# Three score banks, one value bank, the extras a round later, and the mixing matrix scaled on ScalarE

**Profile.** The page is one execution under the profiler, slowest core; times in us unless marked ns, Lnnn a source line. Parts: engine busy times, 40 slices in busy tenths (PEclk is TensorE's granted clock), DMA queues, the critical chain, the costliest instruction groups (busy, mean ns, idle before and its releaser), DMA issues.

```text
span 2939.7 us, 70386 instructions
## 1 busy us (share of the span) xinstructions
PE 2530.0 (86%) x21633; PEld 2285.2 (78%) x21634; DVE 1871.6 (64%) x5996; ACT 1484.1 (50%) x4076; POOL 1625.7 (55%) x1788
## 2 busy tenths in 40 slices
PE   0121799999999999999999999992999999999998
PEld 0011788888888888888888888881888888888887
DVE  6873878888878887877878878775333333333332
ACT  0122666666666666666666666664333333333333
POOL 1377456666566666666656666633444444444444
PEclk9999999999999999999999999995999999999999
DMA  3221000000000000000000000007222222222222
GB/s 104 81 66 48 4 17 23 14 23 17 16 21 16 23 17 17 20 17 22 18 16 21 17 19 21 11 20 248 33 36 38 36 36 37 36 36 37 35 37 31
DMA packets 124242, 101.68 MB, mean 35 GB/s; under 512 B 48387, under 2 KB 113136, under 8 KB 123872
## 3 DMA queue, kind: packets, MB, share of 16 engines
q0 software_dynamic: 42032, 41.71, 8.6%
q1 hardware_dynamic: 81968, 56.83, 6.8%
HBM read 59.15 MB, written 39.05 MB: 33 GB/s over the span
## 4 chain that ended last, share of the span: by engine, by line
PE 57%; DVE 17%; issue 10%; POOL 10%; SPq 3%; DMA 2%; ACT 2%; POOLq 0%; DVEq 0%; ACTq 0%
PE bank L1106 16%; PE bank L1122 9%; PE bank L969 9%; PE bank L980 6%; PE bank L994 4%; PE bank L947 3%; PE bank L1004 3%; PE bank L1115 3%; DVE nmax L1275 3%; DVE wz L1284 3%; SPq L433 3%; POOL n L650 3%; POOL xs L574 3%; DVE qh L1251 2%; DVE oh L1345 1%
## 5 line engine op out<-in xcount | busy, mean ns | idle before, releaser
L969 PE MATMUL bank<-kT,qh 128*120 128x262 f32 x4320 | 732.1, 300 | 49.2 <-ACT prob L805 22.2
L980 PE MATMUL bank<-wz,prob 121*88 121x120 f32 x5184 | 667.4, 264 | 0.5 <-DVE wz L1284 0.4
L969 PEld LDWEIGHTS bank<-kT,qh 128*120 128x120 f32 x4320 | 568.8, 183 | 120.4 <-issue 110.8
L814 ACT ACTIVATE pT<-bank 88x360 f32<-88x360 f32 (+1 forms) x864 | 400.5, 464 | 453.5 <-PE bank L980 450.3
L980 PEld LDWEIGHTS bank<-wz,prob 121*88 121x88 f32 x5184 | 593.8, 156 | 1.3 <-DVE wz L1284 1.3
L1275 DVE TENSOR_REDUCE nmax<-bank 120x1 f32<-120x262 f32 x864 | 365.7, 423 | 252.9 <-PE bank L969 241.5
L613 POOL TENSOR_TENSOR q_full<-qs,late 128x840 f32<-128x840 f32 (+1 forms) x256 | 403.2, 1597 | 183.4 <-DVE qh L1251 155.0
L805 ACT ACTIVATE prob<-bank,nmax 120x262 f32<-120x262 f32 x864 | 408.6, 473 | 116.6 <-DVE nmax L1275 109.6
L1106 PE MATMUL bank<-wgu,x_hi 128*128 x1242 | 464.7, 428 | 1.6 <-DVE x_lo L1477 1.4
L1284 DVE TENSOR_SCALAR wz<-late,rz 128x120 f32<-128x120 f32 x864 | 427.8, 495 | 30.8 <-DVE rz L1279 0.3
L1483 DVE TENSOR_TENSOR hh<-sg,bank 128x256 f32<-128x256 f32 x414 | 174.4, 421 | 402.8 <-ACT sg L887 402.8
(11 more groups left out here) (180 smaller groups left out, 3506.8 us busy)
## 6 DMA issues: line engine op xcount, KB each, us to landing
xe<-x SPq DMA_DIRECT2D x32, 281.2 KB
wgu<-WgT SPq DMA_DIRECT2D x8, 768.0 KB, 12.2
wgu<-WuT SPq DMA_DIRECT2D x8, 768.0 KB, 13.9
wd<-WdT SPq DMA_DIRECT2D x1, 4608.0 KB, 28.4
x_in<-xs SPq DMA_DIRECT2D x32, 133.4 KB
x_res<-xs SPq DMA_DIRECT2D x32, 132.0 KB
out<-hres SPq DMA_DIRECT2D x32, 132.0 KB
n_rows<-n SPq DMA_DIRECT2D x32, 132.0 KB
```

Source lines behind the costliest of these rows:

```text
L814: nc.scalar.activation(pT[:, :, :, QT * r:QT * r + n], bank[2 + at][0:TILE, 0:3 * H * n].rearrange("p (t h q) -> p t h q", t=3, h=H), ACT. ...
L969: ins = pe.matmul(bank[side(odd, r)][0:ROWS, 0:KEEP], qh[:, q, ROWS * r:ROWS * r + ROWS], kT[:, (4 * odd + k) * KEEP:(4 * odd + k + 1) * K ...
L980: ins = pe.matmul(bank[2 + at][0:TILE, H * n * t:H * n * (t + 1)].rearrange("p (h q) -> p h q", h=H), prob[0:ROWS + 1, (b * RT + r) % P_RI ...
```

**Starting point.**

| what | value |
|---|---|
| time, median of 3 runs | 2943.68 us (2941.89 to 2944.49) |
| the profiled execution's own time | 2941.59 us |
| its span in the profile | 2939.7 us |
| busy share of the span | PE 86%, VectorE 64%, GpSimd 55%, ScalarE 50% |
| busy in the 100 us from 1000 us (attention) | PE 95.61, VectorE 81.68, ScalarE 65.27, GpSimd 62.42 us |
| busy in the 800 us from 2100 us (experts) | PE 800.00, VectorE 255.13, ScalarE 292.14, GpSimd 380.18 us |
| granted TensorE clock in both stretches | 1.00 of full speed |

**Task.**

```python
x_kept = top_k(layernorm(x) . w)                      # 375 -> 262 tokens
q, k, v = qkv(layernorm(x_kept))                      # 12 heads of 16
attn = einsum('bhnm,hg->bgnm', q @ k.T, w_l) + b_l    # heads mixed before
attn = softmax(attn, axis=-1)
attn = einsum('bhnm,hg->bgnm', attn, w_w) + b_w       # heads mixed after
h = x_kept + (attn @ v) @ w_proj + b_proj
out = h + top-2-of-8 experts(layernorm(h))
```

**Change tried.** Scores go round three PSUM banks (0, 1, 5) in place of two, and TensorE waits for the exponential of three rounds before in place of two. Both halves of the values share bank 4, so that a half waits until the half before it has been copied out. The copy of the scaled mixing matrix moves from VectorE to ScalarE, behind the exponential of the next round. The n2 transposes, the routing and the positions come one round later (15, 17, 22 become 16, 18, 23), as does the rounding of the third query group (24, 25 become 25, 26); the fourth group's slots are written in another way and stay where they were.

```diff
--- before.py
+++ after.py
@@ -387,10 +387,11 @@
 
 
 
-        PROJ, N2T, ROUTE, POS = 8, 15, 17, 22
+        PROJ, N2T, ROUTE, POS = 8, 16, 18, 23
         HN, HNT, QQ, KK, VV = 0, 1, 3, 5, 10
 
         AV = (18, 4)
+        VALUES_OUT = (22, 7)
 
         def lagging(b, r, lag, prev, this):
 
@@ -398,19 +399,23 @@
                 return [(b, r - lag)] if this else []
             return [(b - 1, r - lag + RT)] if prev else []
 
-        def side(odd, r, lag=0):
-
-            return (odd + r - lag) % 2
-
-
-
-        HALF_SLOTS = {(0, 0): 11, (0, 1): 12, (1, 0): 15, (1, 1): 16, (2, 0): 24, (2, 1): 25, (3, 0): 0, (3, 1): 7}
-        assert all(HALF_SLOTS[g, j] >= GT * (g + 1) for g in range(NG - 1) for j in range(2))
+
+        SCORES, TURNED, VALUES = (0, 1, 5), (2, 3), 4
+
+        def score_bank(r):
+            return bank[SCORES[r % 3]]
+
+        def turned_bank(b, r):
+            return bank[TURNED[(b * RT + r) % 2]]
+
+
+        HALF_SLOTS = {(0, 0): 11, (0, 1): 12, (1, 0): 15, (1, 1): 16, (2, 0): 25, (2, 1): 26, (3, 0): RT, (3, 1): RT + 7}
+        assert all(HALF_SLOTS[g, j] >= min(RT, GT * (g + 1)) for g in range(NG) for j in range(2))
 
         def halves(b, r, behind, nxt, this, prev):
 
-            return [(b + 1 if g < NG - 1 else b, g, j) for (g, j), at in HALF_SLOTS.items()
-                    if at + behind == r and (nxt if g < NG - 1 else this and prev)]
+            own = [(b, g, j) for (g, j), at in HALF_SLOTS.items() if at + behind == r + RT and this and prev]
+            return own + [(b + 1, g, j) for (g, j), at in HALF_SLOTS.items() if at + behind == r and nxt]
 
         def value_steps(b, r, prev, this):
 
@@ -419,7 +424,7 @@
 
         def values_over(b, r, prev, this):
 
-            return [(bb, p) for bb, p, have in ((b, 0, this), (b - 1, 1, prev)) if have and r == AV[p] + QUADS]
+            return [(bb, p) for bb, p, have in ((b, 0, this), (b - 1, 1, prev)) if have and r == VALUES_OUT[p]]
 
 
         @block.sync
@@ -799,20 +804,25 @@
                 wait(act, s_psum, (b - 1) * RT + GT * g + tiles_of(g))
                 nc.scalar.activation(qh[:, 2 * j, g * GW:g * GW + n], q_full[:, g % 2, j, 0:n], ACT.Copy).then_inc(qh_hi, 1)
 
-            def exp_out(b, r, at):
+            def exp_out(b, r):
                 act.wait_ge(max_done, b * RT + r + 1)
                 wait(act, t_psum, b * RT + r - P_RING + 1)
-                nc.scalar.activation(prob[0:ROWS, (b * RT + r) % P_RING, 0:KEEP], bank[at][0:ROWS, 0:KEEP], ACT.Exp,
+                nc.scalar.activation(prob[0:ROWS, (b * RT + r) % P_RING, 0:KEEP], score_bank(r)[0:ROWS, 0:KEEP], ACT.Exp,
                                      bias=nmax[0:ROWS, r:r + 1], accum_out=zsum[0:ROWS, r:r + 1]).then_inc(exp_done, 1)
 
-            def p_out(b, r, at):
+            def mix_scaled(b, r):
+                act.wait_ge(rz_ready, b * RT + r + 1)
+                wait(act, t_psum, b * RT + r - Z_RING + 1)
+                nc.scalar.activation(wz[:, (b * RT + r) % Z_RING, :], mix, ACT.Copy, scale=rz[:, r:r + 1]).then_inc(wz_ready, 1)
+
+            def p_out(b, r):
 
                 n, half = queries_of(r), half_of(r)
                 act.wait_ge(t_psum, b * RT + r + 1)
                 if r == HALVES[half][0]:
                     wait(act, u_psum, QUADS * (2 * (b - 1) + half + 1))
                 nc.scalar.activation(pT[:, :, :, QT * r:QT * r + n],
-                                     bank[2 + at][0:TILE, 0:3 * H * n].rearrange("p (t h q) -> p t h q", t=3, h=H),
+                                     turned_bank(b, r)[0:TILE, 0:3 * H * n].rearrange("p (t h q) -> p t h q", t=3, h=H),
                                      ACT.Copy).then_inc(p_ready, 1)
 
             def soft2(b):
@@ -834,9 +844,11 @@
                     if prev and r == ROUTE + 4:
                         soft2(b - 1)
                     for bb, q in lagging(b, r, LAG_T, prev, this):
-                        p_out(bb, q, side(odd, r, LAG_T))
+                        p_out(bb, q)
                     if this:
-                        exp_out(b, r, side(odd, r))
+                        exp_out(b, r)
+                    for bb, q in lagging(b, r, 1, prev, this):
+                        mix_scaled(bb, q)
                     for bb, g, j in halves(b, r, 0, nxt, this, prev):
                         q_hi(bb, g, j)
 
@@ -962,22 +974,22 @@
                     pe.wait_ge(kT_ready, b + 1)
                     pe.wait_ge(kT_again, b + 1)
                 pe.wait_ge(qh_lo, 2 * (b * NG + r // GT + 1))
-                wait(pe, exp_done, b * RT + r - 1)
+                wait(pe, exp_done, b * RT + r - 2)
 
                 products = ((0, 0), (1, 0), (0, 1), (2, 2), (3, 3))
                 for i, (q, k) in enumerate(products):
-                    ins = pe.matmul(bank[side(odd, r)][0:ROWS, 0:KEEP], qh[:, q, ROWS * r:ROWS * r + ROWS],
+                    ins = pe.matmul(score_bank(r)[0:ROWS, 0:KEEP], qh[:, q, ROWS * r:ROWS * r + ROWS],
                                     kT[:, (4 * odd + k) * KEEP:(4 * odd + k + 1) * KEEP], start=(i == 0), stop=(i == len(products) - 1))
                 ins.then_inc(s_psum, 1)
 
 
-            def mix_turn(b, r, at):
+            def mix_turn(b, r):
                 n = queries_of(r)
                 pe.wait_ge(wz_ready, b * RT + r + 1)
                 wait(pe, p_ready, b * RT + r - 1)
                 moving = wz[0:ROWS + 1, (b * RT + r) % Z_RING, :].rearrange("p (h q) -> p h q", h=H)[:, :, 0:n]
                 for t in range(3):
-                    ins = pe.matmul(bank[2 + at][0:TILE, H * n * t:H * n * (t + 1)].rearrange("p (h q) -> p h q", h=H),
+                    ins = pe.matmul(turned_bank(b, r)[0:TILE, H * n * t:H * n * (t + 1)].rearrange("p (h q) -> p h q", h=H),
                                     prob[0:ROWS + 1, (b * RT + r) % P_RING, TILE * t:TILE * t + TILE], moving, start=True, stop=True)
                 ins.then_inc(t_psum, 1)
 
@@ -987,11 +999,11 @@
                 pe.wait_ge(v_ready, b + 1)
                 pe.wait_ge(p_ready, b * RT + first + count)
                 if s == 0:
-                    wait(pe, oT_ready, 2 * (b - 1) + p + 1)
+                    wait(pe, oT_ready, 2 * b + p)
                 for t in range(3):
                     for i in range(QUAD):
                         h = QUAD * s + i
-                        ins = pe.matmul(bank[4 + p][COLS * i:COLS * i + COLS, n * s:n * s + n], vp[:, odd, t, h, :], pT[:, t, h, at:at + n],
+                        ins = pe.matmul(bank[VALUES][COLS * i:COLS * i + COLS, n * s:n * s + n], vp[:, odd, t, h, :], pT[:, t, h, at:at + n],
                                         start=(t == 0), stop=(t == 2), tile_position=(0, COLS * i))
                 ins.then_inc(u_psum, 1)
 
@@ -1032,7 +1044,7 @@
                     if this:
                         scores(b, r, odd)
                     for bb, q in lagging(b, r, LAG_T, prev, this):
-                        mix_turn(bb, q, side(odd, r, LAG_T))
+                        mix_turn(bb, q)
                     for bb, p, s in value_steps(b, r, prev, this):
                         av(bb, p, s, bb % 2)
                     if nxt and r == HNT:
@@ -1270,25 +1282,20 @@
                                             bv[0:n, :].rearrange("p (h d) -> p h d", h=H), ALU.add)
                 ins.then_inc(v_ready, 1)
 
-            def row_max(b, r, at):
+            def row_max(b, r):
                 dve.wait_ge(s_psum, b * RT + r + 1)
-                dve.tensor_reduce(nmax[0:ROWS, r:r + 1], bank[at][0:ROWS, 0:KEEP], AX.X, ALU.max, negate=True).then_inc(max_done, 1)
+                dve.tensor_reduce(nmax[0:ROWS, r:r + 1], score_bank(r)[0:ROWS, 0:KEEP], AX.X, ALU.max, negate=True).then_inc(max_done, 1)
 
             def row_recip(b, r):
                 dve.wait_ge(exp_done, b * RT + r + 1)
                 dve.reciprocal(rz[0:ROWS, r:r + 1], zsum[0:ROWS, r:r + 1]).then_inc(rz_ready, 1)
 
-            def mix_scaled(b, r):
-                dve.wait_ge(rz_ready, b * RT + r + 1)
-                wait(dve, t_psum, b * RT + r - Z_RING + 1)
-                dve.tensor_scalar(wz[:, (b * RT + r) % Z_RING, :], mix, rz[:, r:r + 1], None, ALU.mult).then_inc(wz_ready, 1)
-
             def oT_out(b, p):
 
                 first, count, at, n = HALVES[p]
                 dve.wait_ge(u_psum, QUADS * (2 * b + p + 1))
                 wait(dve, proj_psum, b)
-                dve.tensor_copy(oT[:, :, at:at + n], bank[4 + p][:, 0:QUADS * n].rearrange("p (k q) -> p k q", k=QUADS)).then_inc(oT_ready, 1)
+                dve.tensor_copy(oT[:, :, at:at + n], bank[VALUES][:, 0:QUADS * n].rearrange("p (k q) -> p k q", k=QUADS)).then_inc(oT_ready, 1)
 
             post_c = Chain(dve, dve_post, 6)
             route_c = Chain(dve, dve_route, 16)
@@ -1383,10 +1390,9 @@
                     if r in between:
                         between[r]()
                     if this:
-                        row_max(b, r, side(odd, r))
```

(2 more changed lines are left out.)

**Effect.** New time over old: 0.9816, so faster.

The changed kernel took 2890.24 us (median of 4 runs, 2888.1 to 2891.61) against 2944.09 us for the kernel before on the same chip: a ratio of 0.9816, 95% interval 0.9804 to 0.9828, or 53.9 us less. The profiled execution has a span of 2888.7 us, VectorE fell from 64% to 52% of it and ScalarE rose from 50% to 58%. The gain lies in the attention: from one batch's n2 transposes to the next took 52.77 us on average over 28 batches before and takes 51.17 us now, and 32 times the difference is 51 us.

A forecast was written before the change was run, and what follows sets the result against it. The prediction took attention to be bound by TensorE except in held rounds and the n2 transposes' wait: 3.9 us a batch, 3.2 us expected back, 102 us over 32 batches. It forecast 2842 us, range 2795 to 2900 us.

The forecast's parts named there:

- the way back to a free score bank: Attention's plain rounds: scores, row maximum, exponential and back to a free bank make a held round 1.61 us, not 1.23.
- VectorE is the late link: Held attention rounds: VectorE, 82% busy, comes late because its in-order queue also carries the scaled mixing matrix.
- Eight held rounds of 0.38 us: Attention: eight of a batch's 27 rounds are held, each losing 0.38 us.
- The waits for rounded queries and for the residual sum: Attention: these waits stay, so 3.2 us of the 3.9 us a batch is expected back.
- 0.495 us for each scaling on VectorE: Attention: moving the scaled mixing matrix takes 27 x 0.495 = 13.4 us a batch off VectorE.
- The n2 transposes' wait of 0.9 us a batch: Attention: n2 transposes wait 0.9 us a batch for GpSimd; one more round, at least 1.23 us, covers it.
- The sum, 3.2 us a batch of the 3.9 us counted: Attention: 8 x 0.38 + 0.9 = 3.9 us lost a batch, 3.2 us expected back, 102 us over 32 batches.
- the one on ScalarE: ScalarE's share rises from 65% to at most 85%; behind consecutive query roundings it may lag a round, absorbed by the third bank.
- The price of the copy: ScalarE's new 120-column instruction costs less than the 0.384 us of 256 columns, under 10.4 us for 27.
- The feared end on the other side: ScalarE's reciprocal wait holds TensorE 0.2 us in each of 27 rounds: about 3015 us; chance of slower by over 0.2%: 0.07.

**Why the prediction was right, and where its sum was off.**

The forecast was 2842 us with a range of 2795 to 2900 us; the kernel took 2890.24 us against 2944.09 us before. Direction and range held, the range by 10 us; the gain was 54 us where 102 us was the likeliest. That the time lies inside the range is in part luck, since a gain that the forecast did not count (0.5 us a batch in round 10) and a loss that it thought covered (1.4 us in rounds 1 to 3) both came.

The main cause of the gain is that VectorE no longer scales the mixing matrix. With that move alone the kernel took 2903.27 us (0.9862); with the matrix back on VectorE and everything else of the change in place it took 2934.81 us (0.997). But this gain doesn't lie where the prediction looked for it, in the plain rounds (0, 12 to 14 and 22 to 26). The move alone made these 0.5 us a batch longer; it won 1.6 us in rounds 10 and 15 to 18, where TensorE had waited for the residual sum and for the n2 transposes' input. What shortened the plain rounds is the third bank with the new slots: by 2.2 us a batch while VectorE still scaled the matrix, by 2.0 us in the whole change.

- What holds a plain round is the way back to a free score bank: right, since with three banks and the new slots rounds 13 and 25 went from 1.61 and 1.65 us to 1.23 us whichever engine scaled the matrix. That VectorE is the late link there: only in part. It was in round 25 and at the two waits. In rounds 13 and 14 it was ScalarE: the exponential that frees the bank started 0.64 and 0.44 us after its row maximum had ended, behind a rounding of queries. In rounds 26 and 0 the two engines came within 0.1 us of each other. With the move alone ScalarE's waits for row maxima between 600 and 1900 us fell from 88.3 to 0.4 us, and still rounds 0, 13, 14 and 26 grew from 1.6 to 1.89 us. With three banks and the matrix on VectorE these waits rose to 139.6 us, and the plain rounds still ran at TensorE's pace.
- Eight held rounds of 0.38 us: five were held by about that (0, 13, 14, 25 and 26, by 0.37 to 0.42 us), three by less (12, 22 and 24, by 0.1 to 0.2 us), 2.3 us a batch in place of 3.0.
- The waits for rounded queries and for the residual sum would stay: neither did. Before they came to 4.7 and 5.9 us between 600 and 1900 us; after the change TensorE has neither, and round 10, where the residual sum was waited for, became 0.5 us shorter. The move alone does the same, and with the matrix back on VectorE the 5.9 us are back.
- 0.495 us for each scaling on VectorE: right as an average, but 3.1 us of the 13.4 us a batch lay in one instruction, that of round 3. In the held rounds it took 0.28 to 0.45 us on average.
- The n2 transposes' wait of 0.9 us a batch would be covered by their later round: the wait vanished, but not for that reason. With the move alone they stayed in round 15 and didn't wait; with the later round but the matrix on VectorE they still waited 10.2 us in 24 batches. So relieving VectorE was enough. Counted from the start of round 8, VectorE had the norm's statistics ready after 9.04 us before and after 8.01 us with the move alone, and GpSimd its normalised rows after 16.48 and 15.30 us; with the matrix back on VectorE the times were those of before (9.04 and 16.48 us).
- The sum, 3.2 us a batch of the 3.9 us counted: this is the term that was mis-sized; the batch became 1.6 us shorter. Some 2.9 us were won, 2.0 in the plain rounds, 0.5 in round 10 and 0.4 in rounds 15 to 18, and 1.4 us were lost in rounds 1 to 3, which grew from 6.05 to 7.48 us.
- The step that failed is the one on ScalarE: that where two roundings of queries follow each other it may fall behind for a round, and that the third score bank absorbs it. Its average was right, below 85% (76.5 us of 100 us measured). But three such rounds stand in a row, 25, 26 and 0, each of 1.89 us on ScalarE, 0.29 us of that for the new copy, against 1.23 us on TensorE: by estimate a debt of 3 x 0.66 = 2.0 us, 0.9 us of it from the copies. The change itself put the three in a row, by moving the third group's roundings from rounds 24 and 25 to 25 and 26; three banks with the old slots weren't run. The third bank let TensorE run on through these rounds and moved the wait to round 3, where it needs the rounded input of the next batch, which stands in the same queue behind that debt. With ScalarE's roundings of two query groups cut to 16 columns each the kernel took 2830.39 us, and of the difference to the changed kernel, 1.90 us a batch, 1.87 us lay in rounds 1 to 3.
- The price of the copy, under 0.384 us because 256 columns take that: a record of it is 0.392 us. In a full queue only 0.28 to 0.29 us passes until the next instruction starts, so the sum hardly suffers.
- The feared end on the other side, that ScalarE's new wait for the reciprocal holds the exponentials in every round, didn't come: the page shows 0.0 us of idle ScalarE ahead of the 864 copies.

The banks and slots together brought another 13 us on top of the move (2903.27 to 2890.24 us), and without it 9 us (2944.1 to 2934.81 us), after falls of TensorE's clock had cost some 15 us. The shares of the score banks, the value bank and the slots weren't measured apart. Nor is it shown that a better order of ScalarE's work exists: with two of the roundings moved from rounds 25 and 26 to 21 and 23 the kernel took 2898.91 us, since VectorE's part of them then met the positions there.

**What to carry to other kernels.**

Before moving work to an engine with a low average, add up its instructions in the rounds where its other work bunches, up to the next point that a deeper buffer doesn't cover; ScalarE had 23% free and was still late by some 2 us there. More buffers don't remove a late engine's debt: they carry it to the first dependence without them. A long wait of one engine for another doesn't show that the other holds the round: ScalarE waited most for VectorE in a kernel whose plain rounds ran at full pace. And where one wait vanishes under a change with several parts, undo each part before saying which removed it.

**What the runs showed of the hardware.**

TensorE's clock fell behind a wait of 1.3 us, and not always. With the matrix on VectorE and three banks TensorE waited 1.32 us for the rounded input of the next batch, after the same work in each batch; in 10 of 30 batches the granted clock of the next 6 us was then 0.72, in the others 1.00. Within such a fall it was 0.50 (from 1147.5 to 1150 us), the lower of its two levels, 1.2 of 2.4 GHz: behind a fall the five products of a round's scores and the start of the next matmuls lie 1.09 us apart, where they lie 0.62 us apart without it. A fall cost 1.5 to 1.6 us, in rounds 3 and 4. In the changed kernel, with a wait of 0.6 us at that place, it happened in one of 30 batches (52.62 us instead of 51.11), and with two roundings moved to rounds 21 and 23, behind a wait of 0.6 us again, in none of 30.

The scaling instruction on VectorE suffered from GpSimd. The 277 of 864 that overlap no record of GpSimd took 0.281 to 0.286 us; the average is 0.495 us. Once in most batches, nearly always in round 3, it took 3.4 us or more (27 of the 864). One that began at 998.31 us of the kernel before lasted until 0.09 us after GpSimd's two multiplications of queries had ended (998.44 to 1001.67). The Trainium skill, "GPSIMD Engine Reference", section Specifications, says that GpSimd's interface to the on-chip memory is shared with VectorE, with contention for instructions of two memory inputs or in a two-port mode; these rows agree with it, though none shows in which mode the scaling ran. On ScalarE the shortest and the longest of 864 copies took 0.382 and 0.426 us.
